# Moving the normalisation and loads of the next token group ahead of the weight split in a prefix loop

**Trace summary.** The page is one execution under the profiler, slowest core; times in us unless marked ns, Lnnn a source line. Parts: engine busy times, 40 slices in busy tenths (PEclk is TensorE's granted clock), DMA queues, the critical chain, the costliest instruction groups (busy, mean ns, idle before and its releaser), DMA issues.

```text
span 5731.4 us, 50525 instructions; the slowest of 8 cores (5702.1 to 5731.4 us)
## 1 busy us (share of the span) xinstructions
PE 4397.2 (77%) x19240; PEld 2077.2 (36%) x19240; DVE 1567.2 (27%) x2225; ACT 824.1 (14%) x1085; POOL 295.7 (5%) x64
## 2 busy tenths in 40 slices
PE   5565556887999865969998659699976586999764
PEld 2222222835444321444443224444432244444321
DVE  4444444123221212132212122322130223221213
ACT  2222222001110022011100220111011202110011
POOL 2232223000000000000000000000000000000000
PEclk8787778988999877989998779899987798999876
DMA  4444454221334311123352111233421121335300
GB/s 153 185 183 162 178 196 169 82 88 52 96 103 96 58 59 37 59 69 101 103 96 52 59 37 59 82 95 103 88 55 55 37 94 39 89 103 102 68 30 22
DMA packets 687392, 515.02 MB, mean 90 GB/s; under 512 B 272889, under 2 KB 653873, under 8 KB 673330
## 3 DMA queue, kind: packets, MB, share of 16 engines
q1 hardware_dynamic: 674482, 427.89, 27.3%
q10 hardware_dynamic: 10368, 75.50, 3.2%
q0 software_dynamic: 2304, 8.39, 0.4%
HBM read 427.85 MB, written 83.89 MB: 89 GB/s over the span
## 4 chain that ended last, share of the span: by engine, by line
PE 65%; DVE 10%; ACT 8%; DMA 6%; POOL 5%; issue 4%; DVEq 0%; ACTq 0%; SPq 0%; POOLq 0%
PE ps L183 64%; POOL wb L207 5%; ACT wb L202 2%; ACT sp L202 2%; DVE Hb L197 2%; DVE tb L197 2%; ACT Hb L202 1%; DVE on_ L197 1%; DVE A L197 1%; DVE rq L197 1%; DMA wa<-wu 1%; DVE ta L197 1%; ACT x L202 1%; PE ps L191 1%; DMA wa<-wd 1%
## 5 line engine op out<-in xcount | busy, mean ns | idle before, releaser
L183 PE MATMUL ps<-hhb 128*128 128x512 bf16 x2304 | 552.7, 406 | 420.5 <-DVE hhb L197 361.5
L183 PE MATMUL ps<-hhb,wa 128*128 128x512 bf16 x3840 | 861.8, 382 | 0.0
L183 PE MATMUL ps<-hhb,wb 128*128 128x512 bf16 x3840 | 860.7, 382 | 0.0
L183 PE MATMUL ps<-Hb,wb 128*128 128x512 bf16 x768 | 344.9, 620 | 337.7 <-DVE Hb L197 337.7
L183 PE MATMUL ps<-A,wa 128*128 128x512 bf16 (+2 forms) x2240 | 559.7, 412 | 52.1 <-DVE A L197 39.9
L183 PEld LDWEIGHTS ps<-hhb,wa 128*128 128x128 bf16 x3840 | 378.1, 99 | 460.3 <-issue 14.0
L183 PEld LDWEIGHTS ps<-hhb,wb 128*128 128x128 bf16 x3840 | 377.8, 98 | 459.4 <-issue 12.7
L183 PEld LDWEIGHTS ps<-hhb 128*128 128x128 bf16 x2304 | 235.8, 103 | 738.5 <-issue 502.0
L183 PE MATMUL ps<-A,wb 128*128 128x512 bf16 (+1 forms) x1984 | 425.8, 376 | 2.6 <-DVE A L197 2.6
L183 PEld LDWEIGHTS ps<-A,wa 128*128 128x128 bf16 (+1 forms) x2240 | 249.1, 114 | 359.6 <-issue 145.2
L197 DVE TENSOR_TENSOR A<-A,ps 128x512 f32<-128x512 f32 x384 | 264.0, 687 | 217.5 <-PE ps L183 210.7
(11 more groups left out here) (124 smaller groups left out, 2893.0 us busy)
## 6 DMA issues: line engine op xcount, KB each, us to landing
stage<-xin SPq DMA_DIRECT2D x64, 512.0 KB, 12.4
wa<-h_wg SPq DMA_DIRECT2D x64, 512.0 KB, 4.2
wa<-l_wg SPq DMA_DIRECT2D x64, 512.0 KB, 5.3
wb<-h_wu SPq DMA_DIRECT2D x64, 512.0 KB, 4.1
wb<-l_wu SPq DMA_DIRECT2D x64, 512.0 KB, 5.4
wa<-wg SPq DMA_DIRECT2D x8, 2048.0 KB, 10.9
wa<-wu SPq DMA_DIRECT2D x8, 2048.0 KB, 10.7
wa<-wd SPq DMA_DIRECT2D x8, 2048.0 KB, 10.5
```

The lines of the kernel that those rows point to most:

```text
L183: last = ee.matmul(o, l, r, start=s, stop=p)
```

**Old kernel.**

- time, median of 3 runs: 5737.82 us (5728.19 to 5835.51)
- profiled execution, its own time: 5732.95 us
- span in its profile, slowest core: 5731.4 us (all cores 5702.1 to 5731.4)
- TensorE matmul busy, whole span: 4397.2 us, 77%
- VectorE, ScalarE, GpSimd busy, whole span: 27%, 14%, 5%
- 500 to 750 us (inside the prefix loop): TensorE, VectorE, ScalarE, GpSimd busy: 139.45, 109.57, 63.18, 71.54 of 250 us
- the same stretch: granted TensorE clock, DMA share, traffic: 0.77, 0.48, 185 GB/s
- 1600 to 1800 us (first tile): TensorE busy, granted clock: 196.44 of 200 us, 0.98

**Reference program.**

```python
def step(S, qkv):                       # causal linear attention, no softmax
    ...
    S = S + jnp.einsum('bhid,bhiv->bhdv', kb, vb)
    return (S, o)
...
h = rmsnorm(x, attn_norm_w)
x = x + linear_attention(h, Wq, Wk, Wv, Wo, attn_out_norm_w)
h = rmsnorm(x, mlp_norm_w)
x = x + jax.nn.silu(h @ Wgate) * (h @ Wup) @ Wdown          # layernorm(x + that)
...
P = x @ U1; H = gelu(P @ V1 + b1); Q = H @ U2; return Q @ V2 + b2   # layernorm(x + that)
```

**Change tried.** The body of the loop is cut into three functions: `pre_loads(g)`, `pre_hprep(g)` (the normalisation) and `pre_gram(g)`. Before, one turn was loads(g), hprep(g), three split blocks, gram(g). Now hprep(0) and two groups of loads stand ahead of the loop, and one turn is gram(g), hprep(g+1), loads(g+2), three split blocks. The two activations on `rq` also name `rq` among what they read. All of the work and all buffers stay the same.

```diff
@@ -374,11 +374,13 @@
 
         sbi = [0]
 
-        for g in range(PREG):
+        def pre_loads(g):
             for c in range(CPT):
                 dma("Y", ap(sb["stage"], c * 1024, [[4096, 128], [1, 1024]]),
                     ap(xin, (g * TT + c * 128) * D, [[D, 128], [1, D]]),
                     writes=[f"st{c}"])
+
+        def pre_hprep(g):
             for pair in range(2):
                 for cc in range(2):
                     c = pair * 2 + cc
@@ -390,9 +392,9 @@
                      AX.X, reads=["x0"], writes=["rq"])
                 s_act(sb["rq"][:, 2:4], sb["rq"][:, 0:2], AF.Ln,
                       bias=sb["ceps"][:, 0:1], scale=sb["cD"][:, 0:1],
-                      reads=["ceps", "cD"], writes=["rq"])
+                      reads=["ceps", "cD", "rq"], writes=["rq"])
                 s_act(sb["rq"][:, 0:2], sb["rq"][:, 2:4], AF.Exp,
-                      scale=sb["cNH"][:, 0:1], reads=["cNH"], writes=["rq"])
+                      scale=sb["cNH"][:, 0:1], reads=["cNH", "rq"], writes=["rq"])
                 hpres = f"hhp{pair}"
                 for cc in range(2):
                     c = pair * 2 + cc
@@ -409,10 +411,8 @@
                          ap(sb["on_"], 0, [[1024, 128], [1, 1024]]),
                          sb["hhb"][:, c * 1024:(c + 1) * 1024],
                          reads=["on_"], writes=[hpres])
-            for _ in range(3):
-                if sbi[0] < len(split_blocks):
-                    emit_split_block(*split_blocks[sbi[0]])
-                    sbi[0] += 1
+
+        def pre_gram(g):
             for pair in range(2):
                 hpres = f"hhp{pair}"
                 for kc in range(KC):
@@ -436,6 +436,20 @@
                              aap(kc * 1024 + half * 512, [[16384, 128], [1, 512]]),
                              aap(kc * 1024 + half * 512, [[16384, 128], [1, 512]]),
                              ps[bank][:, :], writes=[res, f"ps{bank}"])
+
+        pre_loads(0)
+        pre_hprep(0)
+        pre_loads(1)
+        for g in range(PREG):
+            pre_gram(g)
+            if g + 1 < PREG:
+                pre_hprep(g + 1)
+            if g + 2 < PREG:
+                pre_loads(g + 2)
+            for _ in range(3):
+                if sbi[0] < len(split_blocks):
+                    emit_split_block(*split_blocks[sbi[0]])
+                    sbi[0] += 1
 
         while sbi[0] < len(split_blocks):
             emit_split_block(*split_blocks[sbi[0]])
```

**Forecast.** The prefix loop was taken as bound by a chain through ScalarE and GpSimd, 81.5 us a turn. Added terms 39 + 115 + 10.5 = 165 us, less about 2, gave 5738 + 163 = 5901 us; predicted 5900, range 5855 to 5930.

**After the run.** The edit cost 2.4% of the run time.

The changed kernel takes 5866.03 us (median; lowest 5855.14) against 5737.82 us before; the ratio of the compared runs is 1.0244, 95% interval 1.0207 to 1.0282. It is slower by 2.4%. Each experiment is given as its ratio to the kernel before, with its profiled execution's own time; by the two profiled executions alone (5866.03 and 5732.95 us) the change cost 133 us, a ratio of 1.0232. The range given, 5855 to 5930 us, holds the result; the point, 5900 us, was 34 us too high.

The account below looks back on a forecast made before the run.

Parts of the forecast that it names:

- exposed first Gram: Start of the prefix loop: the Gram of group 0 has no split beside it, adding 39 us.
- last turn's load: Last turn of the prefix loop: no normalisation hides its first weight load, adding 10.5 us.
- nothing would be taken off the chain: Prefix loop: ScalarE still alternates normalisation and split, Gram still hides behind a split, so nothing is removed.
- squares that run early: Start of the prefix loop: the first squares of group 1 run early, taking off about 2 us.
- queue term: SyncE's queue: the turn's first weight load waits behind stage loads, 11.5 us in each of ten turns, 115 us.
- no term that makes the kernel faster: Whole kernel: the prediction saw nothing that shortens it and gave faster a chance of 0.02.
- The other side: Prefix loop: stage blocks released early, weight load does not stall, 5788 us; within 2% had chance 0.06.

**Why the prediction was right, and where it was mis-sized.**

In the prefix loop ScalarE does two jobs in turn: it normalises 512 tokens (24.3 us), and it copies three blocks of weights that are being split into a bf16 high and low part, each loaded into one buffer by SyncE's queue. The main cause of the slowdown: at the end of each turn's normalisation, the weight load that the next copy needs had only just been issued, because SyncE's queue had been standing at stage loads (the next tokens) whose buffer was still being read. That cost 88.7 us of waits in ten turns, of the 131.3 us by which the loop grew; the other 42.6 are 38.1 us of an exposed first Gram and 10.5 us of the last turn's load, less 6.6 us that the split blocks got faster (0.6 us are not accounted for). Putting these loads back behind the weight blocks, with all else of the change kept, brought the kernel from 1.0244 of the old time to 1.0085; moving them forward in the old kernel, with nothing else changed, took it to 1.0154.

**That nothing would be taken off the chain held, but for 6.6 us (below).** The prediction argued that ScalarE alternates between normalisation and split in both orders and that the Gram products of each group were hidden behind the split already. In the traces normalisation takes 24.3 us of ScalarE's time before and after, TensorE's busy time in the loop is 557.4 us in both, and in turns 1 to 11 of the old loop normalisation starts at most 0.9 us after the last subtraction, so stage data was never waited for. Reordering moved no work off this chain.

**The exposed first Gram, forecast at 39 us less 2 for squares that run early, was 38.1 us.** The first weight copy, less its own wait, moved from 37.7 to 100.1 us, of which 24.3 us are a normalisation that had merely moved. The credit for the squares was real: VectorE came to group 1 at 78.67 us, 41.0 us late, and 2.9 of these came back because ScalarE had formed the squares before. Leaving out the first group's Gram ended the loop 38.2 us earlier and brought the kernel from 1.0244 to 1.0164.

**The last turn's load, forecast at 10.5 us, was 10.5 us**: in the changed kernel the last subtraction of the turn before ends at 1070.16 us and the copy starts at 1080.68.

**The queue term had the right mechanism and the wrong size: 115 us forecast, 88.7 measured.** The prediction had the weight load held back until the last stage block was read, and then arriving too late; the part that was mis-sized is how long it then takes, "takes 10.5 us and one more for the stage block ahead of it", 11.5 us in each of ten turns. The 10.5 us came from loads that go out together with a 1 MB store of the low weight part. DMA issues of the kernel before, 551 to 563 us:

```profile
wa<-wu SPq DMA_DIRECT2D x1, 2048.0 KB, 10.5
l_wu<-wb ACTq DMA_DIRECT2D x1, 1024.0 KB, 10.6
```

The delayed load runs when that store has ended, with one 512 KB stage block beside it, and lands in 8.2 us (919 to 932 us of the changed kernel). The moment of issue was forecast rightly: some 0.6 us before normalisation ends. So the wait is 7.8 to 8.8 us in seven of the ten turns, not 11.5. That the missing store is what makes it faster was not tried by itself. In the first two turns the wait was 11.4 and 11.0 us and in the fourth 9.5: there the delayed loads took 11.9, 11.0 and 9.9 us to land, though no store ran beside them. Early loads are slower in the kernel before too: from the end of a subtraction to the third copy passed 14.1 us in its first turn and 10.9 in its last. No run tells why.

**One term was missing, -6.6 us.** The prediction saw no term that makes the kernel faster. The 12 turns of split took 694.6 us, against 701.2 before, and the gain is at the third block: from the end of the second subtraction to the third copy passed 132.4 us over the 12 turns, against 140.9, while the same stretch at the second block took 136.4 against 134.5. In the old order the stage loads, 2 MB, go out together with the third weight load of a turn (before, 574 to 588 us):

```profile
wa<-wu SPq DMA_DIRECT2D x1, 2048.0 KB, 10.9
stage<-xin SPq DMA_DIRECT2D x4, 512.0 KB, 12.9
```

In the new order they go out during normalisation. With the stage loads alone moved ahead in the old kernel the stretch at the third block took 130.4 us, and with them put back behind the weight blocks of the changed kernel 139.0. This is the only thing that the change gave back.

**The other side.** The prediction's strongest way to a time within 2% was that the weight load would not stall, giving 5788 us. With the stage loads put back behind the weight blocks the stall was absent and the profiled execution took 5776.5 us: the price of that case was about right, and its condition, stage blocks released well before normalisation ends, was false, since the last block is read 1.2 us before it ends.

The Trainium skill, page "DMA: Bandwidth & Descriptors", section "Issuing engines are not separate DMA queues", says that issuing DMAs from several engines at once saves only the sequencer's time for the issue, usually small. Here moving loads to another issuing engine saved much more, because the queue that issues them also waits for their buffer: with the same stage loads issued from ScalarE's queue at the same points, the kernel went from 1.0244 to 1.0087 of the old time, some 90 us, for 40 loads whose issues take 0.34 us each, 14 us together.

**What to carry to other kernels.**

A prefetch that is issued early is not early if its buffer is still in use: in a queue that takes its instructions in order it holds back everything behind it. Before moving a load forward, find when its buffer is released and what stands behind it in the same queue; put loads that can go at once ahead of those that must wait, or give the waiting ones another queue. And when two chains already alternate on one engine, do not expect a gain from swapping their order: here it took nothing off the engine and left one piece exposed at each end of the loop, 38.1 us of Gram at the start and 10.5 us of a load at the end.

**What was not expected.**

- Forty stage loads issued from ScalarE's queue in place of SyncE's, 0.34 us each, cost ScalarE nothing that shows: normalisation took 24.3 us with and without them, and in the turn looked at each of the four issues fell while an activation was running (the first at 581.14, the activation from 581.12 to 582.18 us).
- The loop of the kernel with these loads on ScalarE's queue ended at 1048.3 us and that of the one with the loads behind the weight blocks at 1054.7, yet their ratios to before, 1.0087 and 1.0085, are the same within their intervals. What follows the loop, the same work in both, took 4734.1 and 4720.3 us in the two profiles; 6 us at the start are not seen through that spread.
